# Attention scores: two fills' low products contract over 64 rows each, side by side, at the end of a period

## The chip, the cores and the metric

The kernel runs on one core of one Trainium2 chip. The metric is the device time of one execution in microseconds. A core has five engines that run their own instruction streams and meet at semaphores: TensorE (PE in the rows, its weight loads PEld), VectorE (DVE), ScalarE (ACT), GpSimd (POOL) and SyncE (SP), which issues most of the transfers. Matrix products land in PSUM, eight banks of 512 fp32 columns.

## The reference

One transformer block on 2 sequences of 512 rows of width 256: a modulated layer norm, attention with 32 query heads and 8 key heads of 64 dimensions, a gated residual, and a mixture-of-experts feed-forward with low-rank experts. The change lies in the attention's scores:

```
q = (hidden_states @ Wq.T).reshape(b, s, H, HD).transpose(0, 2, 1, 3)
k = (hidden_states @ Wk.T).reshape(b, s, KVH, HD).transpose(0, 2, 1, 3)
...
q = apply_rope(q)
k = apply_rope(k)
...
logits = jnp.einsum('bhqd,bhkd->bhqk', q, k) * scale
logits = jnp.where(causal, logits, jnp.finfo(dtype).min)
attn = jax.nn.softmax(logits, axis=-1)
out = jnp.einsum('bhqk,bhkd->bhqd', attn, v)
out = out.transpose(0, 2, 1, 3).reshape(b, s, H * HD)
return out @ Wo.T
```

## The kernel before

**Two fp16 parts.** Every fp32 operand of a large product is held as a high and a low fp16 part, and a product is made of high x high, high x low and low x high. For the scores a head has 64 dimensions and TensorE 128 rows, so `qT` holds a head's high part in rows 0 to 63 and its low part in rows 64 to 127, and `kT_h` holds the key's high part twice, in both halves: one product over 128 rows gives high x high plus low x high. The low part of the key is in rows 0 to 63 of `kT_l`; rows 64 to 127 of it are zeros, set once by a memset on GpSimd. A second product over 128 rows with the same query weights therefore adds high x low.

**Heads and periods.** The 64 heads (2 sequences of 32) are worked off in a software pipeline, written out by hand as one loop over periods `n` from -3 to 63 on each engine. A head `m` has causal scores in four query tiles of 128 rows, with 512, 384, 256 and 128 key columns for tiles 3, 2, 1, 0. They go to PSUM in three fills, `FILLS = ([3], [2, 0], [1])`, of 512, 384 + 128 and 256 columns, which use two banks by turns (`S_BANK + (m + f) % 2`). In period `n` TensorE issues, in this order: the transposes of head `n+1`'s exponentials (ten of 128 x 128, fp32), the value products of head `n`, fill 2 of head `n+2`, one projection step, fill 0 of head `n+3`, in even periods an output projection, the second projection step if there is one, and fill 1 of head `n+3`. Each projection step computes part of the keys, queries or values of a later group of four heads; they last until about period 49.

**VectorE** takes in period `n`, strictly in this order: the row minimum of fill 0 of head `n+2` (`row_max`, which reads the bank, adds the causal mask, scales by a negative factor and keeps the minimum), in odd periods the addition of an output product, the minima of fill 1, the low part of the first transposes (`probs_low`), the normalisation of head `n`, the minimum of fill 2 and the rest of the low parts. `s_done` counts the fills that TensorE has finished, `maxed` the fills that VectorE has read; a fill waits until the bank's former fill has been read:

```
wait(pe, maxed, 3 * m + f - 1)
```

**ScalarE** makes the high parts of the transposes (`probs_high`) and the exponentials, empties projections (`tile_out`) and makes the high parts of rotated queries and keys (`rotated_high`). **GpSimd** does the rotary products and sums of queries and keys, the low part of the rotated values (`rotated_low`), the low parts of the weights and of the outputs (`output_low`). **SP** writes a rotated item (`rot16`: high and low part of four heads, 32 dimensions a piece) to DRAM (`spill_item`) and reads it back in the layout of `qT` or of `kT_h` and `kT_l` (`fetch_item`). There are 20 such items, 4 of keys and 16 of queries; the first ones at the start take shorter ways.

Of the kernel before, what the change touches and what calls it, by code (L numbers as in the profile page):

```python
# [7 lines left out]
F32 = mybir.dt.float32  # L8
F16 = mybir.dt.float16
I32 = mybir.dt.int32  # L10
ALU = mybir.AluOpType
ACT = mybir.ActivationFunctionType
AX = mybir.AxisListType

P = 128
B, S, D = 2, 512, 256
H, KVH, HD = 32, 8, 64
# [4 lines left out]
G = H // KVH  # L22
UNITS = B * KVH
HEADS = B * H
# [38 lines left out]
TILES, ITEMS = [], []  # L63
# [41 lines left out]
def out_bank(n):  # L105

    return 7 if n in LATE_OUT else 5
# [12 lines left out]
def wait(eng, sem, value):  # L120

    if value < 1:
        return
    eng.wait_ge(sem, value)
# [8 lines left out]
def block_kernel(nc, x, chunks, cos, sin, cT, wmod, gateT, out, spill, gate_rows):  # L133
    ctx = ExitStack()
    with ctx:
# [6 lines left out]
        ps = ctx.enter_context(nc.psum_tensor("ps", [P, 8, 512], F32))  # L142
        S_BANK, PT_BANK, PV_BANK, MISC_BANK = 0, 2, 5, 6
# [38 lines left out]
        qT = at_sb("qT", [P, 2 * G, S], F16)  # L182
        kT_h = at_sb("kT_h", [P, 2, 4, S], F16)
        kT_l = at_sb("kT_l", [P, 2, 4, S], F16)
# [3 lines left out]
        rot = at_sb("rot", [P, 2, 2, S])  # L188
        rot16 = at_sb("rot16", [P, 2, 2, 2, S], F16)
# [70 lines left out]
        def late_stage(i):  # L260
# [11 lines left out]
        k_ones, s_const = sem("k_ones"), sem("s_const")  # L272
# [14 lines left out]
        rot_pool, rot_dve, rot_high, low_pool, low_dve = (  # L287
            sem(k) for k in ("rot_pool", "rot_dve", "rot_high", "low_pool", "low_dve"))
# [3 lines left out]
        spilled, q_landed, k_landed = ([sem(f"{k}{i}") for i in range(2)] for k in ("spilled", "q_landed", "k_landed"))  # L292
        s_done, maxed, exp_done, pt_done, ph_ready, pl_ready, pv_done = (
            sem(k) for k in ("s_done", "maxed", "exp_done", "pt_done", "ph_ready", "pl_ready", "pv_done"))
# [14 lines left out]
        rot_h, rot_l = rot16[:, :, 0], rot16[:, :, 1]  # L309

        def q_slot(u, j):
            return (u % 2) * G + j

        def rotated(eng, it):

            if it < 2:
                eng.wait_ge(rot_dve, it + 1)
            else:
                eng.wait_ge(rot_pool, it - 1)
# [22 lines left out]
        def _(sp):  # L342
# [12 lines left out]
            def fetch_item(it):  # L355

                kind, n = ITEMS[it]
                sp.wait_ge(spilled[it % 2], 16 * (it // 2 + 1))
                rows = spill[it].rearrange("(r j) s -> r j s", j=4)
                if kind == "q":  # L360
                    wait(sp, s_done, 12 * (n - 1))
                    first = 2 if it == 1 else 0
                    at = q_slot(n, 0)
                    sp.dma_start(qT[:, at + first:at + G, :], rows[:, first:]).then_inc(q_landed[n % 2], 16)
                else:
                    wait(sp, s_done, 48 * (n - 1))
                    first = 1 if it == 0 else 0
                    for at in (0, HD):
                        sp.dma_start(kT_h[at:at + HD, n % 2, first:, :], rows[0:HD, first:]).then_inc(k_landed[n % 2], 16)
                    sp.dma_start(kT_l[0:HD, n % 2, first:, :], rows[HD:P, first:]).then_inc(k_landed[n % 2], 16)  # L370

            def transpose_outputs(p):

# [42 lines left out]
            for n in range(FIRST_PERIOD, HEADS):  # L416
# [5 lines left out]
                for it in range(DIRECT, len(ITEMS)):  # L422
                    kind, m = ITEMS[it]
# [24 lines left out]
        def _(pe):  # L448
# [85 lines left out]
            def scores(m, f):  # L534

                u, j = m // G, m % G
                sg, kv = u // 4, u % 4
                bank = S_BANK + (m + f) % 2
                if f == 0:
                    if m < 2:  # L540
                        pe.wait_ge(q_first[m], 64)
                    else:
                        pe.wait_ge(q_landed[u % 2], 16 * (u // 2 + 1))
                    if m == 0:
                        pe.wait_ge(k_first, 96)
                    elif m == 4 or m % 16 == 0:
                        pe.wait_ge(k_landed[sg % 2], 48 * (sg // 2 + 1))
                if m == 0 and f == 1:
                    pe.wait_ge(mod_sb, 2)
                wait(pe, maxed, 3 * m + f - 1)  # L550
                off = 0
                for qt in FILLS[f]:
                    w = (qt + 1) * P
                    c = slice(qt * P, (qt + 1) * P)
                    pe.matmul(ps[:, bank, off:off + w], qT[:, q_slot(u, j), c], kT_h[:, sg % 2, kv, 0:w],  # L555
                              start=True, stop=False)
                    mm = pe.matmul(ps[:, bank, off:off + w], qT[:, q_slot(u, j), c], kT_l[:, sg % 2, kv, 0:w],  # L557
                                   start=False, stop=True)
                    off += w
                mm.then_inc(s_done, 1)  # L560

            def transpose_probs(m):

# [106 lines left out]
            for n in range(FIRST_PERIOD, HEADS):  # L670
                if n == HEADS - 2:
                    pe.wait_ge(op_added, (n - 10) // 2)
                    output(W - 1, 2, out_bank(n))
                if 0 <= n + 1 < HEADS:
                    transpose_probs(n + 1)
                if n == HEADS - 1:
                    pe.wait_ge(fs["lg"], 1)
                    output(W - 1, 3, MISC_BANK)
                if n >= 0:
                    values(n)  # L680
                if 0 <= n + 2 < HEADS:
                    scores(n + 2, 2)
                steps = range(steps_before(n), steps_before(n + 1))
                for step in steps[:1]:
                    project(step)
                if n in XN2_AT:
                    pe.wait_ge(normed, n + 1)
                    transpose_rows(XN2_AT.index(n), PV_BANK, xn2, xnT_mm, T)
                if n == GATES_AT:
                    pe.wait_ge(normed, n + 1)  # L690
                    pe.wait_ge(g_m, 2)
                    pe.transpose(ps[0:2 * B * DK, PV_BANK, 0:P], g_abs[:, :, :, :].rearrange("p i b k -> p (i b k)"), ident[:, :])\
                      .then_inc(turned, 1)
                if n == 56:
                    pe.wait_ge(op_added, (LATE_OUT[1] - 10) // 2 + 1)
                    transpose_rows(0, 6, xn_f[:, 0:T], xnT_mm, B * T)
                    transpose_rows(1, 7, xn_f[:, 0:T], xnT_mm, B * T)
                if n == 60:
                    gate_logits(0)
                if n + 3 < HEADS:  # L700
                    scores(n + 3, 0)
                if n >= 10 and n % 2 == 0 and n < HEADS - 2:
                    if out_bank(n) == PV_BANK:
                        pe.wait_ge(normed, n + 1)
                    else:
                        pe.wait_ge(op_added, (n - 10) // 2)
                        if n == LATE_OUT[0]:
                            pe.wait_ge(raw_out, RAW_COUNT[-1])
                        if n == 58:
                            pe.wait_ge(fs["h2h"], DK)  # L710
                    output((n - 10) // 8, (n - 10) % 8 // 2, out_bank(n), range(2 if n in HALVED else 4))
                if n - 1 in HALVED:
                    output((n - 11) // 8, (n - 11) % 8 // 2, out_bank(n - 1), range(2, 4))
                for step in steps[1:]:
                    project(step)
                if n + 3 < HEADS:
                    scores(n + 3, 1)
                if n == -1:
                    modulation((10, 11), PV_BANK)

# [230 lines left out]
        def _(act):  # L951
# [48 lines left out]
            def rotated_high(it):  # L1000
                rotated(act, it)
                act.wait_ge(spilled[it % 2], 16 * (it // 2))
                if it == 2:
                    act.wait_ge(k_first, 96)
                if it == 3:
                    for head in range(2):
                        act.wait_ge(q_first[head], 64)
                act.activation(rot_h[:, it % 2, :, :], rot[:, it % 2, :, :], ACT.Copy).then_inc(rot_high, 1)  # L1008

            def tile_out(i):  # L1010

# [642 lines left out]
        def _(pool):  # L1654
            pool.memset(eps[:, :], EPS).then_inc(k_ones, 1)
            pool.memset(ident[:, :], 0.0).then_inc(k_ones, 1)
            pool.memset(causal[:, :], 0.0).then_inc(k_ones, 1)
            pool.memset(kT_l[:, :, :, :].rearrange("p a b c -> p (a b c)").bitcast(F32), 0.0).then_inc(k_ones, 1)
            pool.memset(vh[:, :, :, :, HD:HD + 1], 1.0).then_inc(k_ones, 1)
            for e in range(E):  # L1660
                pool.memset(rev[:, e:e + 1], float(E - e)).then_inc(k_ones, 1)
# [40 lines left out]

            def rotated_low(it):
                pool.wait_ge(rot_high, it - 1)
                pool.tensor_tensor(rot_l[:, it % 2, :, :], rot[:, it % 2, :, :], rot_h[:, it % 2, :, :], ALU.subtract)\  # L1705
                    .then_inc(low_pool, 1)

            def output_low(p):
                pool.wait_ge(onh_ready, p + 1)
# [250 lines left out]
```

## Time and profile before

| what | value |
|---|---|
| median of 3 runs | 451.76 us |
| the runs | 453.52, 448.95, 451.76 us |
| span of the profiled execution, first to last instruction | 447.9 us |
| from that span to the lowest run | 1.05 us |

The profile's execution is stated by its span alone; what lies around the span on the device is not in the profile, so a sum is made against 447.9 us. In the rows below L numbers are lines of the kernel before; a row of instructions shows output<-input, the shape, how many, and for lists the busy time and mean length in ns. The lines that matter are L555 and L557 (scores, high and low), L574 (transposes), L489 to L491 (projections and outputs), L1384 (row minima), L1392 (low parts of transposes), L1420 (output addition), L1401 and L1405 (normalisation), L1705 (rotated low parts).

### The profile page before, as it was taken

What the parts mean: (1) busy time and instruction counts of PE and PEld (TensorE: products, weight loads), DVE (VectorE), ACT (ScalarE), POOL (GpSimd) and SP (SyncE); (2) the same over time, 40 slices, a digit from 0 to 9 for tenths busy, and PEclk for the clock granted to TensorE, in tenths of its full rate; (3) what the DMA queues carried; (4) which work ended last, traced back from release to release, by engine and by line L of the source; (5) the groups of instructions that cost most, each with busy time, mean ns of one, the idle gap of its engine ahead of it and who ended that gap; (6) DMA issues with size and microseconds to landing.
All of it is one profiled execution on the core that took longest, in us unless ns stands there. A gap on an engine that the chain in (4) does not pass through costs nothing.

```text
span 447.9 us, 12339 instructions
## 1 busy us (share of the span) xinstructions
PE 427.4 (95%) x4513; PEld 308.2 (69%) x4513; DVE 359.7 (80%) x995; ACT 349.4 (78%) x643; POOL 342.2 (76%) x305
## 2 busy tenths in 40 slices
PE   8989999899999999999999999998999989999994
PEld 4557777687877888778788787886866444554563
DVE  5978798688898889888888998998866778545567
ACT  4688999889899899989989979989846456743441
POOL 5677999997699986769999896874324894486692
PEclk9999999999999999999999999999999999999999
DMA  8466426658132694334349332257110000000001
GB/s 288 153 204 200 135 60 187 141 149 211 26 119 65 186 224 140 100 71 133 95 130 212 98 95 61 84 158 129 25 25 0 1 1 2 0 1 0 25 23 49
DMA packets 57020, 44.86 MB, mean 100 GB/s; under 512 B 35768, under 2 KB 48512, under 8 KB 56960
## 3 DMA queue, kind: packets, MB, share of 16 engines
q1 hardware_dynamic: 56352, 43.41, 35.9%
q8 instruction: 37, 0.61, 0.5%
q10 hardware_dynamic: 608, 0.66, 0.4%
q14 instruction: 23, 0.19, 0.1%
HBM read 23.93 MB, written 11.54 MB: 79 GB/s over the span
## 4 chain that ended last, share of the span: by engine, by line
PE 66%; POOL 12%; DVE 7%; issue 5%; ACT 4%; DMA 3%; SPq 2%; DVEq 0%; ACTq 0%; POOLq 0%
PE ps L574 11%; PE ps L489 10%; PE ps L491 9%; PE ps L490 9%; PE ps L555 5%; PE ps L557 5%; PE ps L820 3%; PE ps L598 3%; PE ps L602 3%; PE ps L600 3%; POOL raw L1686 2%; POOL rot L1686 2%; PE ps L850 2%; POOL rot L1705 2%; POOL on_l L1710 1%
## 5 line engine op out<-in xcount | busy, mean ns | idle before, releaser
L1392 DVE SCALAR_TENSOR_TENSOR pl<-ps,ph 128x512 f16<-128x512 f32 (+1 forms) x128 | 105.1, 821 | 21.9 <-ACT ph L1036 18.5
L1029 ACT ACTIVATE prob<-prob,least 128x512 f32<-128x512 f32 (+3 forms) x256 | 122.5, 554 | 0.0
L1384 DVE CUSTOM_DVE_ANT_0 prob<-ps,causal 128x512 f32<-128x512 f32 (+3 forms) x256 | 117.4, 484 | 5.1 <-PE ps L557 3.9
L1036 ACT ACTIVATE ph<-ps 128x512 f16<-128x512 f32 (+1 forms) x128 | 86.8, 700 | 20.2 <-PE ps L574 17.9
L574 PE MATMUL ps<-ident,prob 128*128 128x128 f32 x640 | 81.8, 274 | 0.7 <-DVE pl L1392 0.6
L555 PE MATMUL ps<-kT_h,qT 128*128 128x512 f16 (+3 forms) x256 | 76.2, 300 | 3.6 <-DVE least L1384 2.7
L574 PEld LDWEIGHTS ps<-ident,prob 128*128 128x128 f32 x640 | 68.9, 141 | 1.9 <-DVE pl L1392 1.3
L557 PE MATMUL ps<-kT_l,qT 128*128 128x512 f16 (+3 forms) x256 | 69.7, 299 | 0.0
L598 PE MATMUL ps<-vh,ph 128*128 128x65 f16 x640 | 64.9, 195 | 0.4 <-DVE pl L1392 0.4
L600 PE MATMUL ps<-vl,ph 128*128 128x64 f16 x640 | 64.9, 193 | 0.0
L602 PE MATMUL ps<-vh,pl 128*128 128x65 f16 x640 | 64.8, 193 | 0.0
L598 PEld LDWEIGHTS ps<-vh,ph 128*128 128x128 f16 x640 | 59.1, 97 | 0.7 <-DVE pl L1392 0.7
L600 PEld LDWEIGHTS ps<-vl,ph 128*128 128x128 f16 x640 | 58.7, 99 | 0.7
L602 PEld LDWEIGHTS ps<-vh,pl 128*128 128x128 f16 x640 | 58.8, 98 | 0.0
L1710 POOL TENSOR_TENSOR on_l<-on,on_h 128x512 f16<-128x512 f32 x31 | 36.1, 1164 | 26.1 <-ACT on_h L1043 26.1
L489 PE MATMUL ps<-hT_h,w_h 128*128 128x512 f16 x128 | 48.5, 379 | 0.3 <-DVE tm L1518 0.2
L491 PE MATMUL ps<-hT_h,w_l 128*128 128x512 f16 x128 | 48.5, 379 | 0.0
L490 PE MATMUL ps<-hT_l,w_h 128*128 128x512 f16 x128 | 48.5, 379 | 0.0
L1675 POOL TENSOR_TENSOR w_l<-wst,w_h 128x512 f16<-128x512 f32 x30 | 35.0, 1169 | 13.4 <-ACT w_h L993 11.0
L1705 POOL TENSOR_TENSOR rot<-rot 128x1024 f16<-128x1024 f32 x18 | 38.5, 2141 | 4.1 <-ACT rot L1008 4.1
L1686 POOL TENSOR_TENSOR raw<-raw,sin_sb 128x1024 f32<-128x1024 f32 x17 | 40.4, 2375 | 0.0
L1762 POOL TENSOR_TENSOR av_l<-av,av_h 128x512 f16<-128x512 f32 x20 | 27.7, 1388 | 16.6 <-ACT av_h L1169 16.5
(224 smaller groups left out, 998.7 us busy)
## 6 DMA issues: line engine op xcount, KB each, us to landing
spill<-rot SPq DMA_DIRECT2D x20, 512.0 KB, 3.2
wst<-chunks SPq DMA_DIRECT2D x30, 256.0 KB, 4.2
qT<-spill SPq DMA_DIRECT2D x15, 512.0 KB, 3.6
kT_h<-spill SPq DMA_DIRECT2D x6, 256.0 KB, 3.8
xs<-x SPq DMA_DIRECT2D x2, 512.0 KB, 5.7
oT<-wmod SPq DMA_DIRECT2D x2, 512.0 KB, 8.8
raw<-chunks SPq DMA_DIRECT2D x4, 256.0 KB, 4.8
out<-xs SPq DMA_DIRECT2D x4, 256.0 KB, 2.1
```

The source lines that it names most:

```text
L489: pe.matmul(o, lh, rh, start=first, stop=False)
L490: pe.matmul(o, lh, rl, start=False, stop=False)
L491: return pe.matmul(o, ll, rh, start=False, stop=last)
L555: pe.matmul(ps[:, bank, off:off + w], qT[:, q_slot(u, j), c], kT_h[:, sg % 2, kv, 0:w], start=True, stop=False)
L557: mm = pe.matmul(ps[:, bank, off:off + w], qT[:, q_slot(u, j), c], kT_l[:, sg % 2, kv, 0:w], start=False, stop=True)
L574: mm = pe.transpose(ps[:, PT_BANK + c // 512, c % 512:c % 512 + P], prob[:, m % 2, c:c + P], ident[:, :])
L598: pe.matmul(ps[:, PV_BANK, at:at + HD + 1], ph[:, m % 2, c:c + P], vh[:, sg % 2, kt, kv, :], start=first, stop=False)
L600: pe.matmul(ps[:, PV_BANK, at:at + HD], ph[:, m % 2, c:c + P], vl[:, sg % 2, kt, kv, :], start=False, stop=False)
L602: mm = pe.matmul(ps[:, PV_BANK, at:at + HD + 1], pl[:, m % 2, c:c + P], vh[:, sg % 2, kt, kv, :], start=False, stop=last)
L1029: act.activation(prob[:, m % 2, c], prob[:, m % 2, c], ACT.Exp, bias=least[:, m % 2, qt:qt + 1], scale=-1.0).then_inc(exp_done, 1)
L1384: ins = dve.tensor_tensor_reduce(prob[:, m % 2, at:at + w], ps[:, bank, off:off + w], causal[:, S - w:S], -1.0 / HD ** 0.5, 3.0e38, ALU.ad ...
L1392: dve.scalar_tensor_tensor(out=pl[:, m % 2, c], in0=ps[:, PT_BANK:PT_BANK + 3, :].rearrange("p a b -> p (a b)")[:, c], scalar=PROB_SCALE, ...
```

## The change

For heads 4 to 63 fills 0 and 1 are scored in another way.

Layout: a query item from the second on (`paired`) writes the high part of query tiles 0 and 2 to rows 0 to 63 as before, but of tiles 1 and 3 to rows 64 to 127, with the low part in the other half. ScalarE does this with one instruction whose output steps in runs of 128; GpSimd's low part becomes two instructions. The keys' low part is fetched into both halves of `kT_l`, one transfer more per key item, and the memset of its zeros shrinks to what the first head needs. A product over 128 rows with `kT_h` is what it was.

Order: where fill 0 stood, only its high product remains (`score_open`). At the period's end `score_pair` issues the high products of fill 1 and then three low products over 64 rows: tile 0 (128 columns, rows 0 to 63, the second bank), tile 3 (512 columns, rows 64 to 127, the first bank), tile 2 (384 columns, rows 0 to 63, the second bank). `s_done` rises by two with the last of them. Fill 2 keeps its place and form.

```diff
+        def high_places(slot):
+            t = rot16[:, slot].rearrange("p h c s -> p (h c s)")
+            return bass.AP(t.tensor, t.offset, [t.ap[0], (2 * P, 4), (2 * S + P, 2), (1, P)])
...
-                    sp.dma_start(kT_l[0:HD, n % 2, first:, :], rows[HD:P, first:]).then_inc(k_landed[n % 2], 16)
+                    for at in (0, HD):
+                        sp.dma_start(kT_l[at:at + HD, n % 2, first:, :], rows[HD:P, first:]).then_inc(k_landed[n % 2], 16)
...
+            def score_open(m):
+                u, sg, kv, at, a, b = score_places(m)
+                pe.wait_ge(q_landed[u % 2], 16 * (u // 2 + 1))
+                if m == 4 or m % 16 == 0:
+                    pe.wait_ge(k_landed[sg % 2], 64 * (sg // 2 + 1))
+                wait(pe, maxed, 3 * m - 1)
+                pe.matmul(ps[:, a, :], qT[:, at, 3 * P:S], kT_h[:, sg % 2, kv, :], start=True, stop=False)
+
+            def score_pair(m):
+                u, sg, kv, at, a, b = score_places(m)
+                wait(pe, maxed, 3 * m)
+                pe.matmul(ps[:, b, 0:3 * P], qT[:, at, 2 * P:3 * P], kT_h[:, sg % 2, kv, 0:3 * P], start=True, stop=False,
+                          skip_group_check=True)
+                pe.matmul(ps[:, b, 3 * P:S], qT[:, at, 0:P], kT_h[:, sg % 2, kv, 0:P], start=False, stop=False,
+                          skip_group_check=True)
+                pe.matmul(ps[:, b, 3 * P:S], qT[0:HD, at, 0:P], kT_l[0:HD, sg % 2, kv, 0:P], start=False, stop=True,
+                          skip_group_check=True)
+                pe.matmul(ps[:, a, :], qT[HD:P, at, 3 * P:S], kT_l[HD:P, sg % 2, kv, :], start=False, stop=True)
+                pe.matmul(ps[:, b, 0:3 * P], qT[0:HD, at, 2 * P:3 * P], kT_l[0:HD, sg % 2, kv, 0:3 * P], start=False, stop=True,
+                          skip_group_check=True).then_inc(s_done, 2)
...
-                if n + 3 < HEADS:
+                if n + 3 < G:
                     scores(n + 3, 0)
+                elif n + 3 < HEADS:
+                    score_open(n + 3)
...
-                if n + 3 < HEADS:
+                if n + 3 < G:
                     scores(n + 3, 1)
+                elif n + 3 < HEADS:
+                    score_pair(n + 3)
...
-                act.activation(rot_h[:, it % 2, :, :], rot[:, it % 2, :, :], ACT.Copy).then_inc(rot_high, 1)
+                if paired(it):
+                    act.activation(high_places(it % 2), by_tile(rot, it % 2), ACT.Copy).then_inc(rot_high, 1)
+                else:
+                    act.activation(rot_h[:, it % 2, :, :], rot[:, it % 2, :, :], ACT.Copy).then_inc(rot_high, 1)
...
-            pool.memset(kT_l[:, :, :, :].rearrange("p a b c -> p (a b c)").bitcast(F32), 0.0).then_inc(k_ones, 1)
+            pool.memset(kT_l[:, 0, 0, :].bitcast(F32), 0.0).then_inc(k_ones, 1)
...
+                if paired(it):
+                    for b in range(2):
+                        high = rot16[:, it % 2, b].rearrange("p c (a b s) -> p c (a b) s", b=2, s=P)[:, :, b, :]
+                        ins = pool.tensor_tensor(low_place_of(it % 2, b), by_tile(rot, it % 2)[:, :, b, :], high, ALU.subtract)
+                    ins.then_inc(low_pool, 1)
```

(`low_place_of` and `by_tile` name runs of 128 columns of the two halves in the same way as `high_places`.)

TensorE in period 2, from the projection step to the transposes that begin period 3, in the kernel before (L491 ends the projection step, L555 are high, L557 low score products):

```order
L491 MATMUL ps<-hT_h,w_l 128x512
L555 MATMUL ps<-kT_h,qT 128x512
L557 MATMUL ps<-kT_l,qT 128x512
L555 MATMUL ps<-kT_h,qT 128x384
L557 MATMUL ps<-kT_l,qT 128x384
L555 MATMUL ps<-kT_h,qT 128x128
L557 MATMUL ps<-kT_l,qT 128x128
L574 MATMUL ps<-ident,prob 128x128 x10
```

and at the same place now (L509 ends the projection step, L592 is `score_open`, L598 to L606 `score_pair`, of which L603 to L606 have 64 rows; L621 the transposes):

```order
L509 MATMUL ps<-hT_h,w_l 128x512
L592 MATMUL ps<-kT_h,qT 128x512
L598 MATMUL ps<-kT_h,qT 128x384
L600 MATMUL ps<-kT_h,qT 128x128
L603 MATMUL ps<-kT_l,qT 128x128
L605 MATMUL ps<-kT_l,qT 128x512
L606 MATMUL ps<-kT_l,qT 128x384
L621 MATMUL ps<-ident,prob 128x128 x10
```

The low product of 512 columns has moved from behind its high one to between the two other low products, and the high products of fill 1 now stand together. In this early period nothing stands between L592 and L598; in later ones it is the output projection and the second projection step, as before.

GpSimd, around the low part of the fifth rotated item, in the kernel before:

```order
L1697 TENSOR_TENSOR rot<-rot,raw 128x512
L1700 TENSOR_TENSOR rot<-rot,raw 128x512
L1705 TENSOR_TENSOR rot<-rot 128x1024
L1710 TENSOR_TENSOR on_l<-on,on_h 128x512
L1675 TENSOR_TENSOR w_l<-wst,w_h 128x512
```

and now:

```order
L1751 TENSOR_TENSOR rot<-rot,raw 128x512
L1754 TENSOR_TENSOR rot<-rot,raw 128x512
L1762 TENSOR_TENSOR rot<-rot 128x4x128 x2
L1770 TENSOR_TENSOR on_l<-on,on_h 128x512
L1729 TENSOR_TENSOR w_l<-wst,w_h 128x512
```

Nothing moves on GpSimd; the low part of a query item is two instructions in the place of one.

## Rows read from the trace of the kernel before

**Rows 1.** The page's first part: busy us, share of the span, instructions.

```profile
PE 427.4 (95%) x4513; PEld 308.2 (69%) x4513; DVE 359.7 (80%) x995; ACT 349.4 (78%) x643; POOL 342.2 (76%) x305
```

**Rows 2.** Busy time by stage; after POOL: granted clock, DMA share, GB/s.

```profile
30.00:88.04 58.04, 52.82 (x639) 39.91 (x639) 46.65 (x148) 54.29 (x103) 53.64 (x36) 1.00 0.54 148
88.04:268.10 180.06, 180.03 (x2257) 144.03 (x2255) 158.78 (x492) 162.24 (x302) 157.88 (x114) 1.00 0.50 129
268.10:325.00 56.90, 53.75 (x766) 45.18 (x765) 50.66 (x163) 53.01 (x101) 35.62 (x39) 1.00 0.38 92
```

**Rows 3.** The chain that ended last: start us, us, what.

```profile
46.43 2.13 POOL rot L1705
...
88.04 1.10 PE ps L574 x10
...
201.71 1.10 PE ps L574 x10
...
206.10 1.10 PE ps L574 x10
...
211.15 1.10 PE ps L574 x10
...
268.10 1.11 PE ps L574 x10
```

**Rows 4.** Score products of 512 columns and their weight loads, grouped: busy us, mean ns.

```profile
L557 PEld LDWEIGHTS ps<-kT_l,qT 128*128 128x128 f16 x256 | 25.1, 98 | 12.0
...
L557 PE MATMUL ps<-kT_l,qT 128*128 128x512 f16 x64 | 24.3, 379 | 0.0
```

**Rows 5.** TensorE at the end of one middle period: start us, us, what.

```profile
204.64 0.38 PE L557 MATMUL ps<-kT_l,qT 128*128 128x512 f16 x1
204.85 0.38 PE L489 MATMUL ps<-hT_h,w_h 128*128 128x512 f16 x1
...
205.50 0.33 PE L555 MATMUL ps<-kT_h,qT 128*128 128x384 f16 x1
...
205.88 0.22 PE L557 MATMUL ps<-kT_l,qT 128*128 128x128 f16 x1
205.94 1.26 PE L574 MATMUL ps<-ident,prob 128*128 128x128 f32 x10
```

**Rows 6.** VectorE through the same period; in brackets idle time before it.

```profile
200.85 0.68 DVE L1384 CUSTOM_DVE_ANT_0 prob<-ps,causal 128x512 f32<-128x512 f32 x1
...
201.46 0.42 DVE L1420 TENSOR_TENSOR acc<-ps,acc 128x256 f32<-128x256 f32 x1
201.90 0.56 DVE L1384 CUSTOM_DVE_ANT_0 prob<-ps,causal 128x384 f32<-128x384 f32 x1
...
202.59 0.08 DVE L1384 DVE_READ_ACCUMULATOR2_ANT least<- 128x1 f32 x1
202.82 0.69 DVE L1392 SCALAR_TENSOR_TENSOR pl<-ps,ph 128x512 f16<-128x512 f32 x1
203.76 0.18 DVE L1401 RECIPROCAL rsum<-ps 128x4 f32<-128x4 f32 x1 [0.24 <-PE ps L602]
...
204.32 0.42 DVE L1384 CUSTOM_DVE_ANT_0 prob<-ps,causal 128x256 f32<-128x256 f32 x1
```

**Rows 7.** VectorE and TensorE at the end of a late period.

```profile
284.40 0.33 PE L555 MATMUL ps<-kT_h,qT 128*128 128x384 f16 x1
...
284.78 0.22 PE L557 MATMUL ps<-kT_l,qT 128*128 128x128 f16 x1
...
285.07 0.68 DVE L1384 CUSTOM_DVE_ANT_0 prob<-ps,causal 128x512 f32<-128x512 f32 x1
```

**Rows 8.** GpSimd's output low parts and rotary sums, grouped; a transfer: KB, us to landing.

```profile
L1710 POOL TENSOR_TENSOR on_l<-on,on_h 128x512 f16<-128x512 f32 x31 | 36.1, 1164 | 26.1 <-ACT on_h L1043 26.1
...
L1697 POOL TENSOR_TENSOR rot<-rot,raw 128x512 f32<-128x512 f32 x18 | 23.0, 1279 | 1.3
...
kT_l<-spill SPq DMA_DIRECT2D x3, 256.0 KB, 5.5
```

More of the change, by code:

```diff
@@ L312, in q_slot, with paired, by_tile, low_place_of @@
             return (u % 2) * G + j
+        def paired(it):
+            return ITEMS[it][0] == "q" and it > 1
+        def by_tile(t, slot):
+            return t[:, slot].rearrange("p c (a b s) -> p (c a) b s", b=2, s=P)
+        def high_places(slot):
+            t = rot16[:, slot].rearrange("p h c s -> p (h c s)")
+            return bass.AP(t.tensor, t.offset, [t.ap[0], (2 * P, 4), (2 * S + P, 2), (1, P)])
+        def low_place_of(slot, b):
+            return rot16[:, slot, 1 - b].rearrange("p c (a b s) -> p (c a) b s", b=2, s=P)[:, :, b, :]
         def rotated(eng, it):
@@ L546, in scores @@
                     elif m == 4 or m % 16 == 0:
-                        pe.wait_ge(k_landed[sg % 2], 48 * (sg // 2 + 1))
+                        pe.wait_ge(k_landed[sg % 2], 64 * (sg // 2 + 1))
                 if m == 0 and f == 1:
@@ L560, in scores, with score_places @@
                 mm.then_inc(s_done, 1)
+            def score_places(m):
+                u = m // G
+                return u, u // 4, u % 4, q_slot(u, m % G), S_BANK + m % 2, S_BANK + (m + 1) % 2
+            def score_open(m):
+                u, sg, kv, at, a, b = score_places(m)
+                pe.wait_ge(q_landed[u % 2], 16 * (u // 2 + 1))
+                if m == 4 or m % 16 == 0:
+                    pe.wait_ge(k_landed[sg % 2], 64 * (sg // 2 + 1))
+                wait(pe, maxed, 3 * m - 1)
[12 more added lines that the diff above has]
+                          skip_group_check=True).then_inc(s_done, 2)
             def transpose_probs(m):
@@ L1704, in rotated_low @@
                 pool.wait_ge(rot_high, it - 1)
-                pool.tensor_tensor(rot_l[:, it % 2, :, :], rot[:, it % 2, :, :], rot_h[:, it % 2, :, :], ALU.subtract)\
-                    .then_inc(low_pool, 1)
+                if paired(it):
+                    for b in range(2):
+                        high = rot16[:, it % 2, b].rearrange("p c (a b s) -> p (c a) b s", b=2, s=P)[:, :, b, :]
+                        ins = pool.tensor_tensor(low_place_of(it % 2, b), by_tile(rot, it % 2)[:, :, b, :], high, ALU.subtract)
+                    ins.then_inc(low_pool, 1)
+                else:
+                    pool.tensor_tensor(rot_l[:, it % 2, :, :], rot[:, it % 2, :, :], rot_h[:, it % 2, :, :], ALU.subtract)\
+                        .then_inc(low_pool, 1)
             def output_low(p):
```

## The prediction

> **What bounds the kernel now.** The page's busy shares come first: TensorE is busy 95% of the span, VectorE 80%, ScalarE 78%, GpSimd 76% [rows 1]. That is an average over stages, so the stages are read next [rows 2]. From 88.04 to 268.10 us, periods 11 to 48, TensorE is busy 180.03 of 180.06 us; before it GpSimd (53.64 of 58.04) and ScalarE (54.29) are full, after it TensorE has 3.2 us of gaps. The chain that ended last agrees [rows 3]: up to the eighties it runs mostly through GpSimd (46.43 is the low part of a query item), and from 88.04 to 268.10 through TensorE from one head's transposes to the next. In this middle stage a period with two projection steps takes 4.39 us (201.71 to 206.10), the next, with one step and an output projection, 5.05 (206.10 to 211.15): 9.44 for two heads, 19 such pairs. What TensorE saves per head there is saved from the span, as long as no engine behind it becomes late. What comes after attention (325 us on) is not touched.
>
> **What the change takes away.** A 512-column product follows its predecessor by 0.21 us (204.64 to 204.85) [rows 5]; that is 2.4 GHz, and the granted clock of the stage is 1.00 [rows 2]. So the four products of the second fill, 1024 columns, take 0.44 (205.50 to 205.94) [rows 5]. Today the low products of fills 0 and 1 stream 512 and 512 columns one after the other. In the changed order they stand together at the period's end; if the two halves of the array work at once, 128 + 384 columns pass on rows 0 to 63 while 512 pass on rows 64 to 127, and 0.215 us of the 0.43 go. The number of products and weight loads is the same. Fill 2's low product now multiplies by real low keys instead of zeros in its lower rows: same columns, same time.
>
> **What it adds on TensorE.** Each of heads 4 to 63 has a change from 128-row to 64-row products and one back. No product of this trace has 64 rows, so the price w of a change is bounded. Downward: the fp32 transposes follow the last fp16 score product at its ordinary distance (205.88 to 205.94, 128 columns) [rows 5], so a change of the kind of product costs nothing here; w = 0. Upward: a product lasts 0.379 [rows 4] and the next starts some 0.216 after it (0.21 as the rows round it [rows 5]), so waiting for an emptied array costs 0.163, and with the next weights only then loaded about 0.10 more (98 ns); w = 0.26 [rows 4]. A gain below zero has no reason. I take w = 0.10, nearer the emptied array than nothing, because it is the row of the thing itself, but not all of it, since the profile only models where a product ends.
>
> The Trainium skill speaks against this change: the page "TensorEngine Tiling (Array Packing)", section "Key Properties", says that "Changing tiling mode (not just tile) drains the TensorE". No run here shows it yet; by it the sum would be that of the first rival below, by the transposes' row that of the second. The same section lets different tiles load and multiply in parallel, and "TensorE: Matmul & The Clock Gate" (Part 3) calls four 32-row tiles 3.07 times as fast; no row here shows that either.
>
> **What it moves.** Fill 0's semaphore now comes with fill 1's, at the period's end. VectorE's first minimum of a head is queued ahead of the output add, the other minima, the two low-part subtractions and the normalisation, so all of these wait with it. Take VectorE around 201.71 [rows 6]. The first minimum ran at 200.85, under the scores; the second fill's started at 201.90, 0.19 after they ended. Now the first minimum can start only where the second did. It takes 0.61, the add after it 0.42, so the second fill's minima come 1.03 later. Behind them VectorE idled 0.15 (202.67 to 202.82) and 0.24 (before the reciprocal), which absorb 0.39; the minimum of fill 2 then ends not at 204.74 but at about 205.38, less w, since the change back stands between the scores' end and the transposes. Who waits for it is the pair's first product, which uses that bank: at 205.50 today, 0.215 earlier in the new order, 205.28 [rows 5]. So TensorE waits about 0.10 - w there, nothing at w = 0.10. In the other period there is no add and 0.66 us more room. ScalarE's last exponential and the low parts move with VectorE; VectorE is busy 158.78 of 180.06 and ScalarE 162.24 [rows 2], so both can follow.
>
> Middle stage, per two heads: -0.43 + 4w + (0.10 - w, if positive). At w = 0.10 this is -0.03, times 19: **-0.6 us**.
>
> Late stage, from 268 us: VectorE is itself the limit, in 8 of the 11 periods that score a head ahead. There fill 1 starts at 284.40, as VectorE has freed the bank, ends at 285.00, and the first minimum follows at 285.07, only 0.07 later: fill 0 was there long before, VectorE itself came then [rows 7]. In the new order the pair starts at the same moment, streams 512 columns of high products, changes, and streams 512 of low ones at once: it ends 0.22 + w + 0.22 + 0.16 later, at 285.00 + w, and the minimum starts 0.19 after that, so 0.12 + w late. Eight times 0.22: **+1.8 us**.
>
> Early stage: GpSimd's chain. The low part of a query item becomes two instructions of 512 columns. One of 1024 takes 2.13 [rows 3]; one of 512 with the same kinds of operands (the outputs' low part) 1.16 [rows 8]; two are 2.33, so +0.2 for 15 items. Read in runs of 128 they might take as long as the rotary sums, 1.28, or +0.43. Two items lie on the chain before 88 us: **+0.4 us** (0.8). The other 13 meet a GpSimd that is busy 157.88 of 180 us: hidden by its gaps; without them +2.5. ScalarE's high part keeps its 1024 elements in one instruction: nothing. The smaller memset ends a start-up stretch in which GpSimd later waits for ScalarE: nothing. Four more key transfers pass SP's queue ahead of weight loads and output transposes. One of 256 KB lands after 5.5 us [rows 8], and the keys are fetched periods ahead of their first use: nothing; if it held up the transposes of one output group, some 0.6 each.
>
> Sum: -0.6 + 1.8 + 0.4 = +1.6 us, against the profiled span of 447.9. That span is 1.05 below the lowest time and 3.9 below the median; nothing in the change touches what lies around it. From the median of 451.76 the forecast is **453.4 us**, no change that can be told: 1% (4.5 us) is about what a measurement of this kernel can tell from none.
>
> **Rivals.** First, the array empties at each change: w = 0.163. Then the middle stage is 19 x (-0.43 + 0.65) = +4.2, the late one 8 x 0.28 = +2.3, the early +0.4: +6.9, **458.7 us**, slower by 1.5%. It decides above w of about 0.14; with weights loaded only after the emptying, w = 0.26, it is 19 x 0.61 + 8 x 0.38 + 0.4 = +15, 466.8. For it: the products before and after a change have partial sums of different length on their way; against: the transposes' row. This is what the skill's rule would do here.
>
> Second, the change of rows is free like that of the transposes: w = 0. Middle 19 x (-0.43 + 0.10) = -6.3, late 8 x 0.12 = +1.0, early +0.4: -4.9, **446.9 us**, 1.1% faster. VectorE's late first minimum and the two outer stages eat over half of the 12.9 us that 60 heads x 0.215 would be.
>
> Third, the change does not do what it says: the halves are streamed one after the other. At w = 0 the middle stage gains nothing and keeps the wait of 0.10, 19 x 0.10 = +1.9; the late one loses 8 x (0.12 + 0.22) = 2.7, the early one 0.4: +5.0, **456.8 us**; with w = 0.10 it is 19 x 0.40 + 8 x 0.44 + 0.4 = +11.5 and 463.3.
>
> **How the numbers follow.** Forecast (w from 0.05 to 0.13) 0.40; first rival 0.37, of which 0.03 still within 1%; second 0.16, of which 0.11 beyond 1% faster; third 0.07. Faster by over 1%: 0.11. Slower by over 1%: 0.37 - 0.03 + 0.07 = 0.41. Within: 0.40 + 0.03 + 0.05 = 0.48. The range reaches down to the second rival, 446.5, and up to w = 0.21, 463.0; beyond lie the weights loaded late and a serial pair with costly changes.
>
> **What would show it.** In the new trace: the three low products starting within 0.06 us of each other and the transposes' start (right: w small; a gap of 0.16 or more before the first low product or before the transposes: first rival); the two-period time against 9.44; VectorE's first minimum 0.19 after the pair's end, each head; in the late stage a period of 3.75 grown by 0.2; GpSimd's two halves near 1.16 each. I am wrong if the changes cost less than 0.05 or more than 0.14, if products of 64 rows have another tail or load time than those of 128, or if ScalarE or GpSimd, with a tenth of their time free, turn late when VectorE's work shifts.

## The result, and the profile after

The changed kernel takes 459.82 us (median of 4 runs, 458.42 to 459.98), the kernel before 451.43 beside it (4 runs, 448.95 to 453.52). The ratio is 1.019, with a 95% interval of 1.0146 to 1.0234: slower by 1.9%. That lies in the range given, 446.5 to 463.0, but the forecast was 453.4 us and no change. The profiled execution has a span of 456.6 us, 8.7 more than before; its run took 458.42, so 1.8 lie around it.

The page's busy line of the changed kernel answers to [rows 1]:

```profile
PE 431.7 (95%) x4513; PEld 298.5 (65%) x4513; DVE 357.9 (78%) x995; ACT 353.7 (77%) x643; POOL 342.8 (75%) x320
```

TensorE has as many products as before, and no less busy time. The stages answer to [rows 2], cut at the corresponding transposes on the chain (us of the stretch, busy us of PE, PEld, DVE, ACT, POOL, then granted clock, DMA share, GB/s):

```profile
30.00:88.45 58.45, 52.98 (x638) 38.37 (x637) 46.32 (x145) 54.38 (x103) 54.15 (x40) 1.00 0.55 152
88.45:275.20 186.75, 184.12 (x2256) 138.03 (x2256) 156.39 (x491) 165.86 (x302) 159.45 (x124) 1.00 0.51 129
275.20:333.00 57.80, 53.61 (x741) 42.10 (x740) 51.30 (x165) 52.29 (x98) 34.69 (x40) 1.00 0.37 91
```

The middle stage has grown from 180.06 to 186.75 us, and TensorE, busy for all but 0.03 us of it before, now stands still for 2.6 (the modelled ends of products cover a part of each wait). By the starts of the transposes of heads 12, 50 and 63 the 8.7 us divide as follows: +0.4 until head 12, +6.7 from 12 to 50, +2.4 from 50 to 63, -0.8 after that.

TensorE at the end of a period, as in [rows 5] (start us, us, what):

```profile
205.51 0.33 PE L598 MATMUL ps<-kT_h,qT 128*128 128x384 f16 x1
205.67 0.22 PE L600 MATMUL ps<-kT_h,qT 128*128 128x128 f16 x1
205.82 0.23 PE L603 MATMUL ps<-kT_l,qT 64*128 64x128 f16 x1
205.83 0.39 PE L605 MATMUL ps<-kT_l,qT 64*128 64x512 f16 x1
205.89 0.32 PE L606 MATMUL ps<-kT_l,qT 64*128 64x384 f16 x1
206.14 1.31 PE L621 MATMUL ps<-ident,prob 128*128 128x128 f32 x10
207.59 0.19 PE L645 MATMUL ps<-vh,ph 128*128 128x65 f16 x1
...
210.22 0.33 PE L598 MATMUL ps<-kT_h,qT 128*128 128x384 f16 x1
```

The halves work at once: the 128- and the 512-column product start within 0.01 us, the next 0.06 later, and 1024 columns are through in 0.32, the change back included. But the first of them stands 0.15 behind the 128-column product ahead of it, where 0.06 was the ordinary distance [rows 5]: about 0.09 to 0.10 for the change. The transposes stand 0.25 behind a product of 384 columns, which streams in 0.16: another 0.09. And the ten transposes last 1.31 instead of 1.26, the extra 0.05 behind the first. The weight loads show the change too:

```profile
205.82 0.09 PEld L603 LDWEIGHTS ps<-kT_l,qT 64*128 64x128 f16 x1 [0.21 <-issue]
...
206.14 1.08 PEld L621 LDWEIGHTS ps<-ident,prob 128*128 128x128 f32 x10 [0.21 <-issue]
```

Before each change the weight loads stand idle for 0.21, and the next load starts together with its product. In the kernel before a weight load starts with the product ahead of its own (205.83 for the product that follows at 205.88).

The value products (L645) begin 1.45 after the transposes do, in the other period of the new kernel 1.15. In the kernel before it was 1.10:

```profile
201.55 1.26 PE L574 MATMUL ps<-ident,prob 128*128 128x128 f32 x10
202.65 0.19 PE L598 MATMUL ps<-vh,ph 128*128 128x65 f16 x1
```

VectorE through the same period answers to [rows 6] (in brackets the idle time ahead, and what ended it):

```profile
206.41 0.69 DVE L1438 CUSTOM_DVE_ANT_0 prob<-ps,causal 128x512 f32<-128x512 f32 x1 [1.07 <-PE ps L606]
...
207.03 0.42 DVE L1474 TENSOR_TENSOR acc<-ps,acc 128x256 f32<-128x256 f32 x1
207.36 0.55 DVE L1438 CUSTOM_DVE_ANT_0 prob<-ps,causal 128x384 f32<-128x384 f32 x1
...
209.25 0.41 DVE L1438 CUSTOM_DVE_ANT_0 prob<-ps,causal 128x256 f32<-128x256 f32 x1
```

The first minimum of a head waits 1.07 for L606, the pair's last product, and the output's addition (L1474) comes behind it. The chain that ended last, compared with [rows 3], shows who needs that addition:

```profile
206.05 0.16 PE ps L605
206.28 0.13 issue
206.41 0.11 DVE prob L1438
...
207.03 0.08 DVE least L1438
207.11 0.35 DVE acc L1474
207.46 0.14 issue
207.59 0.19 PE ps L645
...
210.93 1.14 PE ps L621 x9
```

In the kernel before, this chain stays on TensorE all through the middle stage. Now, in every period with two projection steps, it leaves TensorE after the scores, runs over VectorE's minimum and addition and returns at the first value product. In the code that is the wait of `values`: the output projection and the value products take turns in one PSUM bank, so the values wait until VectorE has read the output out of it.

```python
if m > 10 and out_bank(m - 1 - (m - 1) % 2) == PV_BANK:
    pe.wait_ge(op_added, (m - 9) // 2)
```

The grouped rows answer to [rows 4] and [rows 8] (busy us, mean ns of one | idle before):

```profile
L605 PE MATMUL ps<-kT_l,qT 64*128 64x512 f16 x60 | 23.2, 386 | 0.0
L603 PE MATMUL ps<-kT_l,qT 64*128 64x128 f16 x60 | 13.6, 226 | 0.0
...
L1762 POOL TENSOR_TENSOR rot<-rot 128x512 f16<-128x512 f32 x30 | 34.2, 1161 | 4.8 <-ACT rot L1060 4.8
```

GpSimd's two halves take 1.161 us each, as the outputs' low part of the same size did (1.164); the runs of 128 cost nothing. A late period, compared with [rows 7]:

```profile
292.55 0.34 PE L598 MATMUL ps<-kT_h,qT 128*128 128x384 f16 x1
...
292.94 0.32 PE L606 MATMUL ps<-kT_l,qT 64*128 64x384 f16 x1
...
293.46 0.69 DVE L1438 CUSTOM_DVE_ANT_0 prob<-ps,causal 128x512 f32<-128x512 f32 x1
```

From the pair's first product to the first minimum it is 0.91 us, where it was 0.67 (284.40 to 285.07).

### The profile page after: what moved, and what is told of

It reads as the page before. It is cut to its first block, busy times and chain, and to the rows that moved or that the text cites. A ratio compares the mean times of both kernels' runs of the same rounds, so it can differ in the third digit from the quotient of the medians.

```text
span 456.6 us, 12358 instructions
## 1 busy us (share of the span) xinstructions
PE 431.7 (95%) x4513; PEld 298.5 (65%) x4513; DVE 357.9 (78%) x995; ACT 353.7 (77%) x643; POOL 342.8 (75%) x320
## 4 chain that ended last, share of the span: by engine, by line
PE 64%; DVE 12%; issue 9%; POOL 8%; ACT 6%; DVEq 0%; ACTq 0%; POOLq 0%
PE ps L507 10%; PE ps L509 10%; PE ps L508 10%; PE ps L621 7%; PE ps L645 3%; PE ps L649 3%; PE ps L647 3%; DVE prob L1438 3%; PE ps L871 3%; DVE pl L1446 2%; PE ps L901 2%; PE ps L592 2%; PE ps L598 2%; PE ps L605 2%; PE ps L603 2%
## 5 line engine op out<-in xcount | busy, mean ns | idle before, releaser
L1083 ACT ACTIVATE prob<-prob,least 128x512 f32<-128x512 f32 (+3 forms) x256 | 124.7, 555 | 0.2
L1090 ACT ACTIVATE ph<-ps 128x512 f16<-128x512 f32 (+1 forms) x128 | 87.8, 701 | 25.6 <-PE ps L621 23.0
L621 PE MATMUL ps<-ident,prob 128*128 128x128 f32 x640 | 84.6, 278 | 0.8 <-DVE pl L1446 0.8
L621 PEld LDWEIGHTS ps<-ident,prob 128*128 128x128 f32 x640 | 68.9, 141 | 14.4 <-issue 11.8
L645 PE MATMUL ps<-vh,ph 128*128 128x65 f16 x640 | 64.8, 194 | 3.4 <-DVE pl L1446 0.3
L645 PEld LDWEIGHTS ps<-vh,ph 128*128 128x128 f16 x640 | 58.9, 97 | 8.2 <-issue 7.6
L507 PE MATMUL ps<-hT_h,w_h 128*128 128x512 f16 x128 | 48.5, 379 | 0.4 <-DVE tm L1572 0.2
L509 PE MATMUL ps<-hT_h,w_l 128*128 128x512 f16 x128 | 48.5, 379 | 0.0
L1740 POOL TENSOR_TENSOR rot<-raw,cos_sb 128x1024 f32<-128x1024 f32 x17 | 40.2, 2365 | 0.0
L507 PE MATMUL ps<-w_h,oT 128*128 128x256 f16 x128 | 34.9, 273 | 3.9 <-DVE on L1459 3.4
L1762 POOL TENSOR_TENSOR rot<-rot 128x512 f16<-128x512 f32 x30 | 34.2, 1161 | 4.8 <-ACT rot L1060 4.8
```

Source lines behind the costliest of these rows:

```text
L507: pe.matmul(o, lh, rh, start=first, stop=False)
L509: return pe.matmul(o, ll, rh, start=False, stop=last)
L621: mm = pe.transpose(ps[:, PT_BANK + c // 512, c % 512:c % 512 + P], prob[:, m % 2, c:c + P], ident[:, :])
L645: pe.matmul(ps[:, PV_BANK, at:at + HD + 1], ph[:, m % 2, c:c + P], vh[:, sg % 2, kt, kv, :], start=first, stop=False)
L1083: act.activation(prob[:, m % 2, c], prob[:, m % 2, c], ACT.Exp, bias=least[:, m % 2, qt:qt + 1], scale=-1.0).then_inc(exp_done, 1)
L1090: act.activation(ph[:, m % 2, c], ps[:, PT_BANK:PT_BANK + 3, :].rearrange("p a b -> p (a b)")[:, c], ACT.Copy, scale=PROB_SCALE).then_inc( ...
```

## The experiments

The theory after the result: of the 6.7 us in the middle stage, 19 x 0.30 = 5.7 are the value products' wait for an addition that now comes about 1 us later, and about 1 us is that two changes of rows in each head cost more than the halves save. The rival is the first one of the prediction: the change of rows itself is the cause. All the ratios below are to the kernel before on the same chip, 450.82 us (19 runs) for the first four and 450.38 (29 runs) for the last three. "Odd" is a period with two projection steps, 4.39 us before, "even" the other, 5.05.

**The addition ahead of the late minimum.** The changed kernel with two statements of VectorE's loop exchanged:

```diff
             for n in range(FIRST_PERIOD, HEADS):
-                if 0 <= n + 2 < HEADS:
-                    row_max(n + 2, 0)
                 if n > 10 and n % 2 == 1 and n - 1 not in HALVED:
                     op_add((n - 11) // 8, (n - 11) % 8 // 2, out_bank(n - 1))
...
+                if 0 <= n + 2 < HEADS:
+                    row_max(n + 2, 0)
```

> The changed kernel with one thing moved: in VectorE's period the addition of the output product stands ahead of the first minimum instead of behind it. Theory A (the loss is a wait: the value products may not enter their bank before the output's addition has emptied it, and the addition now stands behind a minimum that comes late): in periods with an addition the value products follow the transposes at 0.11 us again instead of 0.41, the period falls from 4.72 to about 4.42, the other one stays at 5.09; 19 x 0.30 = 5.7 us less than the changed kernel's 459.8, so about 454. Theory B (the loss is the array that empties at each change of rows): within 1 us of 459.8.

Measured: 454.09 us (10 runs, 452.44 to 457.18), ratio 1.0071 (1.0041 to 1.0101). The wait is gone: TensorE goes from the transposes to the values in 1.14 (1.10 in the kernel before, plus the slower first transpose), and an odd period is 4.41 to 4.43 us. TensorE in such a period, and VectorE beside it:

```profile
203.22 0.32 PE L606 MATMUL ps<-kT_l,qT 64*128 64x384 f16 x1
203.48 1.31 PE L621 MATMUL ps<-ident,prob 128*128 128x128 f32 x10
204.62 0.19 PE L645 MATMUL ps<-vh,ph 128*128 128x65 f16 x1
```

```profile
203.05 0.42 DVE L1474 TENSOR_TENSOR acc<-ps,acc 128x256 f32<-128x256 f32 x1 [0.37 <-PE ps L509]
203.75 0.69 DVE L1438 CUSTOM_DVE_ANT_0 prob<-ps,causal 128x512 f32<-128x512 f32 x1 [0.28 <-PE ps L606]
```

The addition now runs while TensorE still streams scores. The middle stage falls from 186.74 to 181.91 us, against 180.05 before. What is left there, +1.9, is 0.03 in nearly all of the 38 periods and four even ones at 5.25 us that were at 5.05, those that begin with the transposes of heads 19, 27, 35 and 43. In such a period the output projection (L507) waits for the normalisation (L1459):

```profile
122.10 1.05 ACT L1060 ACTIVATE rot<-rot 128x1024 f16<-128x1024 f32 x1
...
124.48 0.42 DVE L1459 TENSOR_TENSOR on<-ps,rsum 128x256 f32<-128x256 f32 x1
...
124.95 0.10 PEld L507 LDWEIGHTS ps<-w_h,oT 128*128 128x128 f16 x1 [0.50 <-DVE on L1459]
```

The same period in the kernel before:

```profile
123.60 0.42 DVE L1405 TENSOR_TENSOR on<-ps,rsum 128x256 f32<-128x256 f32 x1
...
123.88 0.38 PE L557 MATMUL ps<-kT_l,qT 128*128 128x512 f16 x1
...
124.09 0.27 PE L489 MATMUL ps<-w_h,oT 128*128 128x256 f16 x1
```

The normalisation comes no later than there: it begins 2.81 us behind the transposes in the kernel before (120.79) and 2.82 here (121.66), and the projection 3.30 behind them in both. But before, TensorE had fill 0's low product (L557) to do until then. The new order has moved that product to the period's end, and TensorE stands still instead. These four periods have the late normalisation in both kernels because ScalarE makes the high part of a rotated item (L1060, 1.05 us) ahead of that of the transposes, which begins 1.39 behind the transposes instead of 0.69.

**The same order, but 128 rows.** The changed kernel with its three low products over all 128 rows, so with no change of rows and no concurrency:

```diff
-                pe.matmul(ps[:, b, 3 * P:S], qT[0:HD, at, 0:P], kT_l[0:HD, sg % 2, kv, 0:P], start=False, stop=True,
+                pe.matmul(ps[:, b, 3 * P:S], qT[:, at, 0:P], kT_l[:, sg % 2, kv, 0:P], start=False, stop=True,
```

(and the other two alike).

> The changed kernel with its layout and order, but the three low products of the pair contract over 128 rows, one after the other (they add low x low, which the others leave out); no product has 64 rows. Theory A: TensorE streams 0.215 more per head and saves two changes of some 0.12, so nothing either way; the first minimum and the addition come as late as before, the value products wait 0.38, two periods take 4.77 + 5.05 = 9.82 against 9.81; with 0.8 more in the late stage 460 to 461. Theory B: without changes of rows the loss goes, 452 to 455.

Measured: 461.45 us (4 runs, 461.21 to 466.12), ratio 1.0232 (1.0174 to 1.029). Without a single 64-row product in the periods it is no faster than the changed kernel. Odd periods take 4.82, even ones 5.05: 19 x 0.43 = 8.2 us, which is the middle stage's whole growth (188.22 against 180.05). Here the trace also names the addition as what the value product waited for:

```profile
199.43 0.42 DVE L1474 TENSOR_TENSOR acc<-ps,acc 128x256 f32<-128x256 f32 x1
...
199.99 0.19 PE L645 MATMUL ps<-vh,ph 128*128 128x65 f16 x1 [0.28 <-DVE acc L1474]
```

The wait is longer than in the changed kernel, since there about 0.14 of the time until the addition's end is taken up by the change back and the slower first transpose.

**Both edits.** 128 rows and the addition first.

> Both edits: 128 rows in the pair's low products (they add low x low) and the addition first. Theory A: two periods take 9.44 as in the kernel before; what stays is the late stage, 8 x 0.34, and the early 0.4: about 454.5, equal to the addition alone with 64 rows within 1 us, because there 64 rows save 0.215 and two changes cost 0.24. Theory B: about the same time, but then some 5 us faster than the addition first with 64 rows.

Measured: 453.39 us (10 runs, 451.99 to 454.99), ratio 1.0053 (1.0024 to 1.0082). The periods are those of the kernel before, 4.39 and 5.05, but for four even ones at 5.25; the middle stage is 180.78. Against the first experiment this is what the 64-row halves are worth with the wait out of the way: the middle stage is 1.1 us longer with them than without.

**The changes alone.** The order of the kernel before, in which the minimum isn't late and nothing runs at once; only fill 1's two low products have 64 rows:

```diff
-                pe.matmul(ps[:, a, :], qT[HD:P, at, 3 * P:S], kT_l[HD:P, sg % 2, kv, :], start=False, stop=True)
...
-                if n + 3 < G:
+                if n + 3 < HEADS:
                     scores(n + 3, 0)
-                elif n + 3 < HEADS:
-                    score_open(n + 3)
```

> The layout of the changed kernel in the order of the kernel before; only the low products of fill 1 contract over 64 rows, one after the other in the same half, so that every head has two changes of rows and nothing is gained by them, and no minimum and no addition comes late. It prices the two changes by themselves. Theory A, with 0.10 into the 64 rows and 0.14 out of them: 38 x 0.24 = 9.2 in the middle stage, 0.8 late, 0.4 early, about 462, periods of 4.63 and 5.30. Theory B, 0.163 and more each: 38 x 0.33 = 12.4, about 465 or more. If a change costs only where both halves run, about 452.

Measured: 460.55 us (4 runs, 460.16 to 462.35), ratio 1.0201 (1.0158 to 1.0244). 36 of the 38 periods are 0.24 to 0.25 us longer, nearly all at 4.63 to 4.65 and 5.30, and the middle stage 9.0 us. TensorE:

```profile
202.03 0.22 PE L600 MATMUL ps<-kT_h,qT 128*128 128x128 f16 x1
202.18 0.23 PE L603 MATMUL ps<-kT_l,qT 64*128 64x128 f16 x1
202.25 0.32 PE L605 MATMUL ps<-kT_l,qT 64*128 64x384 f16 x1
202.50 1.31 PE L620 MATMUL ps<-ident,prob 128*128 128x128 f32 x10
```

The distances are those of the changed kernel: 0.15 into 64 rows, 0.25 behind 384 columns, 0.05 in the transposes. So two changes cost 0.245 us, and the concurrency of 512 columns saves 0.215: a loss of 0.03 per head before any wait.

**The layout alone.** Both calls back to `scores`; what stays are the two halves of the queries, the second copy of the low keys, the extra transfers and GpSimd's two instructions.

> The changed kernel's layout alone (query parts by tile, keys' low part in both halves, GpSimd's low part in two instructions, the extra key transfers, the small memset), with the scores in the order and the 128 rows of the kernel before (their low products add low x low). Theory A: GpSimd's 0.2 for two items on the early chain and nothing else, about 451.2 against 450.8 before, within 1 us. A rival, that the layout's GpSimd and transfer work carries part of the loss: 453 or more.

Measured: 452.09 us (10 runs, 450.78 to 453.9), ratio 1.002 (0.9992 to 1.0049): not to be told from nothing; the interval reaches up to 2.2 us.

**The kernel before with the addition first**, the same exchange of statements as in the first experiment.

> The kernel before with the addition of the output product ahead of the first minimum. Theory A: there the first minimum comes early and the second fill's minima wait for TensorE behind it, so the addition's place is free: within 1 us of 450.8, and the values follow the transposes at 0.11 us in either. A rival, that the addition first is a gain of its own in any kernel: 448 or less.

Measured: 450.54 us (10 runs, 448.89 to 451.89), ratio 0.9995 (0.9966 to 1.0024). The order of the addition is worth nothing where the first minimum is early, so the first experiment's gain is the removal of the new wait and no separate one.

**The pair turned round.** The addition first; the 64-row products ahead of the high ones of fill 1, so that the first minimum is released earlier and the change back meets a product of the 16-bit type instead of a transpose; heads from 53 on as in the kernel before:

```diff
...
+                pe.matmul(ps[:, b, 3 * P:S], qT[0:HD, at, 0:P], kT_l[0:HD, sg % 2, kv, 0:P], start=True, stop=False,
...
+                pe.matmul(ps[:, a, :], qT[HD:P, at, 3 * P:S], kT_l[HD:P, sg % 2, kv, :], start=False, stop=True)\
+                  .then_inc(s_done, 1)
+                pe.matmul(ps[:, b, 0:3 * P], qT[0:HD, at, 2 * P:3 * P], kT_l[0:HD, sg % 2, kv, 0:3 * P], start=False, stop=False,
...
+                pe.matmul(ps[:, b, 0:3 * P], qT[:, at, 2 * P:3 * P], kT_h[:, sg % 2, kv, 0:3 * P], start=False, stop=True,
...
+                pe.matmul(ps[:, b, 3 * P:S], qT[:, at, 0:P], kT_h[:, sg % 2, kv, 0:P], start=False, stop=True,
...
```

> The addition first, and the pair turned round: the three 64-row low products stand first, tile 3's with its own semaphore, and the two high products of fill 1, 128 rows, come behind them; heads from 53 on are scored as in the kernel before. Theory A: the first minimum comes 0.22 earlier, the return to 128 rows meets an fp16 product and not the fp32 transposes, so it costs 0.09 and not 0.14; per two heads -0.43 + 4 x 0.095 = -0.05, no late stage: 450 to 451.5, the kernel before within what can be told. If the return costs 0.14 in front of any product, 452 to 453.

Measured: 453.03 us (12 runs, 451.18 to 454.63), ratio 1.0046 (1.0016 to 1.0076). TensorE in an even period:

```profile
201.77 0.27 PE L509 MATMUL ps<-w_h,oT 128*128 128x256 f16 x1
...
201.98 0.39 PE L600 MATMUL ps<-kT_l,qT 64*128 64x512 f16 x1
202.04 0.32 PE L602 MATMUL ps<-kT_l,qT 64*128 64x384 f16 x1
202.30 0.34 PE L604 MATMUL ps<-kT_h,qT 128*128 128x384 f16 x1
202.47 0.22 PE L606 MATMUL ps<-kT_h,qT 128*128 128x128 f16 x1
202.53 1.26 PE L621 MATMUL ps<-ident,prob 128*128 128x128 f32 x10
```

Into 64 rows it is 0.21 behind a 256-column product that streams in 0.11, back 0.26 behind one that streams in 0.16: 0.10 each way, and the transposes are at 1.26 again. Two changes cost about 0.20, the concurrency saves 0.215, and the periods are at best those of the kernel before, 4.38 and 5.05. The same four even ones are at 5.25 to 5.26 that were at 5.05, since the output projection has lost its cover as above. This is the best of this form that was run, and it is 0.5% slower than the kernel before; a part of that may be the layout.

## Where the prediction was right and where it was wrong

- **The bound** held: TensorE sets the middle stage, and there the time went.
- **The concurrency** held: 0.215 us a head are saved; the third rival did not happen.
- **The price of the changes** was mis-sized. w = 0.10 was right for the way in, and for the way back to a 16-bit product (0.09 to 0.10); the transposes' slower first step, 0.05, was not in the term. Two changes measured 0.245 instead of 0.20, so -0.43 + 4w was to be -0.03 per two heads and is +0.06: 19 x 0.06 = 1.1 us instead of -0.6. The bound of 0.26 had the weights loaded only after the change; that they are, but load and product start together (205.82), and the 98 ns of a load are not added. The Trainium skill's "TensorEngine Tiling (Array Packing)", section "Key Properties", says that a change of tiling mode drains the array, and that different tiles load and multiply in parallel. The traces agree with the second, 0.01 us between the two starts, and with the first as far as a change costs time, 0.10 each way; that is less than the 0.163 which an emptied array would have taken by [rows 4].
- **VectorE's shift** was nearly right: "the second fill's minima come 1.03 later". Counted from the transposes they come 0.87 later, 1.22 behind them (207.36) instead of 0.35 [rows 6]. The addition, which began 0.09 ahead of the transposes, begins 0.89 behind them, 0.98 later.
- **"Who waits for it is the pair's first product"** is the step that failed. That product does not wait: its bank's minimum ends at 209.66 and L598 starts at 210.22. The waiter is the first value product, through the wait for the addition. The trace of before already held the slack: the addition ended at 201.88 [rows 6], and the values began at 202.65, 0.77 later. Of that, 0.14 pass between the addition's end and a waiting value product's start, as the new trace shows (207.45 to 207.59). A shift of 0.98 overdraws the 0.63 left by 0.35, and 0.05 of that is taken up by the longer transposes: 0.30. The prediction listed the addition among what "wait with it", and then followed only the minima. 19 x 0.30 = 5.7 us. With the addition first the middle stage gets back 4.8 of them, as five even periods become some 0.17 longer, four of them by the projection's lost cover, for which the prediction had no term either.
- **The late stage** was forecast at +1.8 and grew by 2.4. The mechanism named is there, the minimum 0.24 later against a forecast of 0.22; with the addition first the stage grew by 1.3 us (56.49 against 55.21) and its six shortest periods, 3.69 to 3.78 before, are at 3.94. The prediction counted eight; the other two, 3.94 and 3.98 before, grew by 0.04 and not at all. The other 1.1 is the same missed wait: in the changed kernel five late periods are at 4.18 to 4.42, and with the addition first the same five are at 3.94 to 3.99.
- **The early stage** was forecast at +0.4 and shows +0.4, but the size is not shown: in the six experiments with this layout head 12 starts at 88.21 to 89.97 us, and in the one without it at 88.48 (87.88 in the kernel before). The part after head 63 is 0.8 shorter, and varies from 123.86 to 125.03 over all kernels; it has no part in the change.

Middle 5.7 + 1.1, late 2.4, early 0.4 and -0.8 make 8.8, against 8.7 us measured. The first rival's time, 458.7, is near the measured one, but not by its mechanism: it wants w above 0.14, and with 128 rows throughout the loss was as large. The chance of a slower kernel, 0.41, rested mostly on it. That the time still lies within the range is luck: its upper end was set by changes at w = 0.21, and the wait that took most of the time was in no term.

Left open: in the changed kernel itself the four even periods are at 5.08 to 5.09, and the normalisation in them begins 2.64 to 2.65 behind the transposes. That the value products' wait in the period ahead gives ScalarE this time is likely, but was not tried; nor was a form that keeps a product ahead of the output projection.

## What to carry to other kernels

When a step moves later on one engine, go through everything queued behind it there, one semaphore at a time, and look up each waiter's slack, above all waiters that share a PSUM bank with another result; the waiter on the same data is only the first of them. Look as well at what the moved step had covered where it stood: here a 512-column product hid the output projection's wait for a normalisation. Before pairing 64-row products inside a stream of 128-row ones, price the two changes: here 0.20 to 0.245 us, as much as 480 to 580 streamed columns at 2.4 GHz (0.215 for 512), so what stands between two changes must save more columns than that. By these numbers several pairs between two changes would; that was not run.

## What the runs showed of the hardware

A change between 128-row and 64-row products costs about 0.10 us in either direction (changed kernel, 0.15 against 0.06 and 0.25 against 0.16). If fp32 transposes come first after the change back, their first step takes 0.05 more (ten last 1.31 instead of 1.26 us); with a 16-bit product between, they don't. At a change the next weight load starts together with its product, after 0.21 us in which no weights are loaded. The mean lengths of products differ little: 64 rows against 128, 386 and 379 ns for 512 columns, 322 and 326 for 384, 226 and 219 for 128, where the profile models the ends.
